# Three more weight groups projected from a rounded and a remainder part, split on GpSimd

## The chip, the cores and the metric

The kernel runs on the eight cores of one Trainium2 chip. Each core does one half of the 256 tokens of one of four batch rows, and needs all 256 tokens of that row for keys and values. The time is that of the slowest core, in microseconds of device time; the median of three runs before the change is 131.32 us (130.21 to 132.15). The engines are named as in the profile: PE (TensorE), DVE (VectorE), ACT (ScalarE), POOL (GpSimd) and SP (SyncE, which here only issues transfers).

## What is computed

One decoder layer with three parts, each followed by a residual sum and a layer norm. Only the first matters for the change:

```
q = (x @ Wq.T) -> 16 heads of 128; k, v = (x @ Wk.T), (x @ Wv.T) -> 8 heads of 128
q, k = rms_norm(q) * q_norm_w, rms_norm(k) * k_norm_w
scores = q @ k.T / sqrt(128), some pairs masked;  probs = softmax(scores)
x = layernorm(x + (probs @ v) @ Wo.T)            # attention
x = layernorm(x + selective_scan(ctx) * silu(x)) # a state space scan over the context, 256 channels, 16 states
x = layernorm(x + ffn(x))                        # ternary weights, squared relu rounded to 8 bits
```

All matrices are float32, x has 256 columns.

## The kernel before

**Groups.** The attention goes in eight groups, one for each key-value head: two query heads, one key head and one value head, so 512 columns of weights. A group's weights are 256 x 512 values and lie in one of four slots of `w_sb` (`RING = 4`, group g in slot g % 4) as 128 partitions x 1024 float32. Each group is a step s of a pipeline over all engines, and their order on every engine is written out by hand:

- PE projects a group for token half t (`project(s, t)`, L1105), turns q and k around (`transpose_qk`, L1132), forms the scores (`scores`, L1146), turns the probabilities around (`transpose_probs`, L1161) and forms the attended values (`attend`, L1179). In step s of the loop at L1254 the order is scores(s), transpose_probs(s-1), project(s+2, 0), transpose_qk(s+1), attend(s-1), project(s+2, 1).
- DVE, in the loop at L950, step s: copy one token half of the projection out of PSUM (`take_qkv`, L754; before or behind the rest of the step), take the row maximum of the scores (`row_max`, L808), scale the key by its inverse norm in place (`take_k(s+1)`, L794: two instructions of 128 x 128, from SBUF to SBUF, at L800), copy half of the turned probabilities (`take_pT`), then one chunk of the state space scan: `input_of` (L339), `scan` (L846) and `output_of` (L857), with `take_kT`, `invert_sums` (L943) and `take_attn` (L837) between them. PE's `transpose_qk(s+1)` waits for `take_k(s+1)`.
- ACT copies the other token half, squares it for the norms (L503), forms the inverse norms (L510, L513), exponentiates the scores (L569), copies q out of PSUM (`take_qT`, L523), and forms the decay factors of the scan (L584) and the sums of the feed-forward weights (L594).
- POOL, in the loop at L474, step s: multiplies the probabilities by the inverse row sums (`normalize`, L451, four instructions at L456) once `invert_sums(s)` of DVE is done; then, if group s+4 is in `SPLIT`, splits its weights; between these it adds up outputs of the scan (`add_y`, L466).

**Split weights.** A group in `SPLIT` (1 to 4 before) is projected from two parts that are declared as rounded float32 (`f32r`). `split_weights(g)` (L436) is two POOL instructions over 128 x 1024: the rounded copy `w_high` (L442), and `w_low = w - w_high` (L445). Group 1 is split by ACT and DVE (L614, L782). Groups 2 and 3 are split ahead of POOL's loop, group 4 behind `normalize(0)`. The parts have two slots, so the split of group g waits until group g-2 is projected (`proj_done`). x is split once in the same way. PE then runs six matmuls for each token half: for each of two chunks of 128 rows, high x high, high x low and low x high (L1120). A group that is not split runs two float32 matmuls for each token half (L1112).

**Transfers.** SP's queue loads par, ctx, xT, the eight groups, then the scan's inputs, `wo_sb`, `x_sb` and last the feed-forward weights in four pieces, which overwrite slots 0 to 3 of `w_sb` (L403 to L408). A piece waits until the group in its slot (4, 5, 6, 7) is no longer needed. That is `weights_read` (L359):

```python
if g in SPLIT:
    weights_split(eng, g)       # w_split >= g - 1: POOL has split the group
else:
    eng.wait_ge(proj_done, (g + 1) * LT)   # PE has projected it
```

Of the kernel before, what the change touches and what calls it, by code (L numbers as in the profile page):

```python
# [8 lines left out]
HEADS, KV_HEADS, HD = 16, 8, 128  # L9
# [29 lines left out]

WHOLE = 1  # L40

SPLIT = range(WHOLE, 5)

CHUNKS_AT = [[], [], [0], [1], [2], [3]]

# [8 lines left out]
def decoder_layer(nc, x, xT, ctxT, params, dt_projT, w_qkvT, w_oT, c_fc, c_projT, out):  # L54
# [13 lines left out]
    with ctx:  # L68
# [283 lines left out]
        def weights_split(eng, g):  # L352

            if g == WHOLE:
                eng.wait_ge(first_split, 2)
            else:
                eng.wait_ge(w_split, g - WHOLE)

        def weights_read(eng, g):  # L359

            if g in SPLIT:
                weights_split(eng, g)
# [52 lines left out]
        def _(pool):  # L415
# [20 lines left out]
            def split_weights(g):  # L436

                pool.wait_ge(w_in[g], 16)
                if g >= WHOLE + 2:

                    pool.wait_ge(proj_done, (g - 1) * LT)
                nc.gpsimd.tensor_scalar(w_parts[0][:, g % 2], w_sb[:, g % RING], 1.0, 1.0, ALU.mult, ALU.mult)\  # L442
                    .then_inc(w_high, 1)
                pool.wait_ge(w_high, g - WHOLE)
                nc.gpsimd.tensor_tensor(w_parts[1][:, g % 2], w_sb[:, g % RING], w_parts[0][:, g % 2].bitcast(f32),  # L445
                                        ALU.subtract).then_inc(w_split, 1)
# [4 lines left out]
            def normalize(s):  # L451

                pool.wait_ge(rsinv_ready, s + 1)
                for t in range(LT):
                    for j in range(REP):
                        last = nc.gpsimd.tensor_scalar(probs[:, s % 2, t, j], probs[:, s % 2, t, j],  # L456
                                                       rsinv[:, s % 2, t * REP + j:t * REP + j + 1], 1.0,
                                                       ALU.mult, ALU.mult)
                last.then_inc(normed, 1)
# [14 lines left out]
            for s in range(STEPS - 2):  # L474
                for k in CHUNKS_AT[s - 1] if s >= 1 else []:
                    add_y(k)
                normalize(s)
                if s + 4 in SPLIT:
                    split_weights(s + 4)
# [619 lines left out]
        def _(pe):  # L1099
# [5 lines left out]
            def project(s, t):  # L1105

                reach(pe, qkv_ready[t], s)
                tokens = slice(t * P, (t + 1) * P)
                if s not in SPLIT:
                    pe.wait_ge(w_in[s], 16)  # L1110
# [291 lines left out]
```

## Time and profile before

| | |
|---|---|
| median of 3 runs | 131.32 us |
| profiled execution, time | 131.74 us |
| its span (slowest core, core 3) | 130.0 us, mean granted TensorE clock 0.937 of full speed |
| the eight cores | spans 127.5 to 130.0 us; clock 0.937 on cores 1, 3 and 5, 0.959 to 0.966 on 0, 2 and 7, 0.973 on 4 and 6 |
| PE busy | 110.3 us (85%) |
| DVE busy | 95.7 us (74%) |
| ACT busy | 93.3 us (72%) |
| POOL busy | 41.5 us (32%) |

The span is the time from the first to the last instruction of the slowest core; 1.74 us of the profiled execution's time lie around it. An engine is busy while an instruction of its own is recorded; an instruction that waits for a resource after it has started counts as busy, so a long duration of an instruction that is elsewhere short is a wait in disguise. The steps s = 0 to 5 of the pipeline lie between 22 and 79 us of the span. Weight loads of PE are listed apart from its matmuls, and one float32 matmul is recorded as two.

### The profile page before, as it was taken

To read this page: it belongs to the slowest core of one execution; us is meant where nothing else is said; L and a number is where in the kernel's file an instruction comes from. 1 tells how busy PE (TensorE), PEld (TensorE's weight loads), DVE (VectorE), ACT (ScalarE), POOL (GpSimd) and SP (SyncE) were. 2 spreads that over 40 slices of the span, in tenths; PEclk is the share of its full clock that TensorE was granted. 3 is DMA by queue.
4 is the path that set the end of the run, shared out by engine and by line. 5 is a ranking of instruction groups with operands and counts; after the bars stand their busy time and mean duration, and the time that the engine had idled before them with its cause. 6 is when DMAs were issued, how large, how long until landed. Compare 5 with 4: busy or idle time off the path is not lost. (4 is left out here: it accounts for less than half of the span.)

```text
span 130.0 us, 1946 instructions; the slowest of 8 cores (127.5 to 130.0 us)
## 1 busy us (share of the span) xinstructions
PE 110.3 (85%) x616; PEld 77.8 (60%) x616; DVE 95.7 (74%) x166; ACT 93.3 (72%) x293; POOL 41.5 (32%) x54
## 2 busy tenths in 40 slices
PE   6629966999699999699999998899999996379940
PEld 6514535577467676356555657668878896364720
DVE  0063957754998989998995995696699899745751
ACT  3064457999897999897999979997895851920611
POOL 4201919008724050024055046015306716050000
PEclk9965799999999999999999999999999999955995
DMA  5697066310879779945005004000000000000001
GB/s 104 140 322 265 0 228 256 127 49 0 148 88 363 144 182 374 366 199 161 3 0 161 0 3 159 5 0 0 3 0 0 3 5 0 0 3 5 0 0 40
DMA packets 3835, 12.69 MB, mean 98 GB/s; under 512 B 456, under 2 KB 880, under 8 KB 3696
## 3 DMA queue, kind: packets, MB, share of 16 engines
q1 hardware_dynamic: 3824, 12.55, 32.9%
q8 instruction: 5, 0.08, 0.3%
q14 instruction: 6, 0.05, 0.2%
HBM read 12.40 MB, written 0.16 MB: 97 GB/s over the span
## 5 line engine op out<-in xcount | busy, mean ns | idle before, releaser
L456 POOL TENSOR_SCALAR probs<-probs,rsinv 128x256 f32<-128x256 f32 x24 | 13.0, 560 | 38.2 <-DVE rsinv L943 38.2
L1112 PE MATMUL PA<-w_sb,xT_sb 128*128 128x512 f32 x32 | 17.7, 690 | 3.4 <-DMA w_sb<-in_w_qkvT 3.4
L846 DVE TENSOR_TENSOR_SCAN st<-dA,dBu 128x1024 f32<-128x1024 f32 x8 | 19.2, 2394 | 0.6 <-ACT dA L584 0.4
L569 ACT ACTIVATE probs<-PC,nbias,rinv 128x256 f32<-128x256 f32 x32 | 17.7, 565 | 1.3 <-DVE nbias L817 0.7
L1152 PE MATMUL PC<-kT,qT 128*128 128x256 f32 x64 | 17.9, 402 | 0.1
L503 ACT ACTIVATE square<-qkv 128x128 bf16<-128x128 f32 x48 | 14.3, 302 | 4.7 <-DVE qkv L758 4.5
L1211 PE MATMUL PA<-wo_sb,attnT 128*128 128x256 f32 x64 | 15.0, 380 | 0.0
L1103 PE MATMUL PD<-warm 128*128 128x128 bf16 x176 | 13.5, 247 | 1.0 <-DVE warm L749 1.0
L584 ACT ACTIVATE dA<-dt,A 128x255 f32<-128x255 f32 x32 | 13.8, 509 | 0.8 <-DVE st L846 0.8
L1103 PEld LDWEIGHTS PD<-warm 128*128 128x128 bf16 x176 | 12.7, 113 | 1.6 <-DVE warm L749 1.0
L1112 PEld LDWEIGHTS PA<-w_sb,xT_sb 128*128 128x128 f32 x32 | 6.8, 225 | 11.0 <-issue 11.0
L1211 PEld LDWEIGHTS PA<-wo_sb,attnT 128*128 128x128 f32 x64 | 11.9, 190 | 2.5 <-issue 1.0
L466 POOL TENSOR_TENSOR y_acc<-y_acc,prod 128x512 f32<-128x512 f32 x6 | 9.7, 1616 | 11.3 <-DVE prod L857 11.3
L1152 PEld LDWEIGHTS PC<-kT,qT 128*128 128x128 f32 x64 | 10.2, 191 | 5.1 <-issue 1.4
L1192 PE MATMUL PD<-pT,qkv 128*128 128x512 f32 x28 | 13.2, 593 | 0.0
L822 DVE TENSOR_REDUCE PB<-PC 128x4 f32<-128x1024 f32 x7 | 8.6, 1231 | 4.3 <-PE PC L1154 4.2
L1142 PE MATMUL PB<-ident,qkv 128*128 128x128 f32 x48 | 6.7, 276 | 4.1 <-DVE qkv L800 4.1
L1142 PEld LDWEIGHTS PB<-ident,qkv 128*128 128x128 f32 x48 | 5.3, 142 | 6.8 <-issue 6.6
L503 ACT ACTIVATION_READ_ACCUMULATOR square<-qkv 128x1 f32 x48 | 9.2, 191 | 0.0
L1120 PE MATMUL PA<-w_high,xT_high 128*128 128x512 f32 x16 | 8.0, 497 | 0.9 <-DVE qkv L758 0.9
L800 DVE TENSOR_SCALAR qkv<-qkv,rinv 128x128 f32<-128x128 f32 x14 | 5.5, 435 | 4.4 <-ACT rinv L513 4.3
L339 DVE TENSOR_TENSOR dBu<-du,b_all 128x1024 f32<-128x1024 f32 x7 | 8.5, 1217 | 0.1
(159 smaller groups left out, 212.2 us busy)
## 6 DMA issues: line engine op xcount, KB each, us to landing
w_sb<-in_w_qkvT SPq DMA_DIRECT2D x8, 512.0 KB, 6.3
b_all<-b_scratch SPq DMA_DIRECT2D x4, 512.0 KB, 10.5
wo_sb<-in_w_oT SPq DMA_DIRECT2D x1, 2048.0 KB, 19.2
c_all<-c_scratch SPq DMA_DIRECT2D x4, 256.0 KB, 10.2
w_sb<-in_c_fc SPq DMA_DIRECT2D x2, 512.0 KB, 12.0
w_sb<-in_c_projT SPq DMA_DIRECT2D x2, 512.0 KB, 4.6
xT_sb<-in_xT SPq DMA_DIRECT2D x1, 256.0 KB, 5.1
x_sb<-in_x SPq DMA_DIRECT2D x1, 256.0 KB, 19.1
```

The costliest lines, as they stand in the source:

```text
L456: last = nc.gpsimd.tensor_scalar(probs[:, s % 2, t, j], probs[:, s % 2, t, j], rsinv[:, s % 2, t * REP + j:t * REP + j + 1], 1.0, ALU.mult ...
L466: nc.gpsimd.tensor_tensor(y_acc[:, k % DC], y_acc[:, k % DC], prod[:, k % 2], ALU.add)\
L503: last = nc.scalar.activation(square[:, t, j], qkv[:, s % 3, t, j * HD:(j + 1) * HD], ACT.Square, accum_out=ssq[:, s % 2, r:r + 1])
L569: last = nc.scalar.activation(probs[:, s % 2, t, j], PC[:, t, j * L:(j + 1) * L], ACT.Exp, bias=nbias[:, s % 2, k:k + 1], scale=rinv[:, s ...
L584: last = nc.scalar.activation(dA[:, k % 2, n, 1:], dt[:, i, 1:], ACT.Exp, scale=A[:, i, q * SN + n:q * SN + n + 1])
L846: nc.vector.tensor_tensor_scan(st[:, :, :].rearrange("p n l -> p (n l)"), dA[:, k % 2].rearrange("p n l -> p (n l)"), dBu[:, k % 2].rearra ...
L1103: nc.tensor.matmul(PD[:, 1, 0:P], warm[:, :], warm[:, :], start=True, stop=True)
L1112: last = nc.tensor.matmul(PA[:, t, :], xT_sb[:, c, tokens], w_sb[:, s % RING, c], start=(c == 0), stop=(c == HC - 1))
L1142: last = nc.tensor.transpose(dst[:, t * P:(t + 1) * P], qkv[:, s % 3, t, j * HD:(j + 1) * HD], ident[:, :])
L1152: nc.tensor.matmul(PC[:, t, j * L:(j + 1) * L], qT[:, j * L + t * P:j * L + (t + 1) * P], kT[:, :], start=True, stop=False)
L1192: last = nc.tensor.matmul(PD[:, 0, :], qkv[:, s % 3, c, (REP + 1) * HD:], pT[:, c], start=(c == 0), stop=(c == LT - 1))
L1211: last = nc.tensor.matmul(PA[:, t, 0:HID], attnT[:, h, tokens], wo_sb[:, h], start=False, stop=(h == HEADS - 1))
```

## The change

One line. `KV_HEADS` is 8, so `SPLIT` is 1 to 7:

```diff
-SPLIT = range(WHOLE, 5)
+SPLIT = range(WHOLE, KV_HEADS)
```

What follows from it in the program:

- in POOL's loop, `split_weights(s + 4)` is now run behind `normalize(s)` also for s = 1, 2 and 3, that is for groups 5, 6 and 7: six more POOL instructions over 128 x 1024, each pair with its waits for the group's weights and for the projection of group g-2;
- `project(5..7, t)` takes the branch with six matmuls for each token half (L1120) in place of two float32 ones (L1112), and waits for `w_split` in place of the load;
- SP's loads of the second to fourth feed-forward piece wait for `w_split` of groups 5, 6 and 7, and no longer for the projections of these groups.

## Rows read from the trace of the kernel before

**Rows 1.** Timeline of PE: start us, us, engine, line, operation, out<-in, count [idle before <-releaser].
```profile
44.34 1.88 PE L1192 MATMUL PD<-pT,qkv 128*128 128x512 f32 x4
...
47.44 0.59 PE L1152 MATMUL PC<-kT,qT 128*128 128x256 f32 x2
...
54.01 1.88 PE L1192 MATMUL PD<-pT,qkv 128*128 128x512 f32 x4
...
57.44 0.59 PE L1152 MATMUL PC<-kT,qT 128*128 128x256 f32 x2
```

**Rows 2.** Timeline of PE, 43 to 63 us.
```profile
43.66 0.84 PE L1142 MATMUL PB<-ident,qkv 128*128 128x128 f32 x6
...
53.33 0.85 PE L1142 MATMUL PB<-ident,qkv 128*128 128x128 f32 x6 [1.01 <-DVE qkv L800]
...
59.94 1.09 PE L1175 MATMUL PD<-ident,probs 128*128 128x128 f32 x8 [0.22 <-POOL probs L456]
...
62.59 0.82 PE L1142 MATMUL PB<-ident,qkv 128*128 128x128 f32 x6
```

**Rows 3.** Timeline of DVE, 48 to 72 us.
```profile
48.32 2.29 DVE L846 TENSOR_TENSOR_SCAN st<-dA,dBu 128x1024 f32<-128x1024 f32 x1
50.65 0.69 DVE L857 TENSOR_TENSOR y_acc<-st,c_all 128x512 f32<-128x512 f32 x1
...
52.60 0.47 DVE L800 TENSOR_SCALAR qkv<-qkv,rinv 128x128 f32<-128x128 f32 x2
...
59.76 1.23 DVE L822 TENSOR_REDUCE PB<-PC 128x4 f32<-128x1024 f32 x1 [0.52 <-PE PC L1154]
...
61.11 0.47 DVE L800 TENSOR_SCALAR qkv<-qkv,rinv 128x128 f32<-128x128 f32 x2
...
69.00 1.23 DVE L822 TENSOR_REDUCE PB<-PC 128x4 f32<-128x1024 f32 x1 [1.02 <-PE PC L1154]
...
71.09 0.48 DVE L800 TENSOR_SCALAR qkv<-qkv,rinv 128x128 f32<-128x128 f32 x2 [0.66 <-ACT rinv L513]
```

**Rows 4.** Windows: stretch, length, PE, PEld, DVE, ACT, POOL busy, clock, DMA share, GB/s.
```profile
61.00:75.80 14.80, 14.59 (x60) 8.25 (x59) 12.85 (x23) 14.57 (x47) 3.57 (x5) 1.00 0.15 46
```

**Rows 5.** Timeline of ACT: the copy of q of group 5.
```profile
63.75 0.61 ACT L523 ACTIVATE qT<-PB 128x512 f32<-128x512 f32 x1
```

**Rows 6.** Timeline of POOL: the split of group 4, and two normalizations.
```profile
31.45 1.04 POOL L442 TENSOR_SCALAR w_high<-w_sb 128x1024 fp32r<-128x1024 f32 x1
32.58 2.37 POOL L445 TENSOR_TENSOR w_low<-w_sb,w_high 128x1024 fp32r<-128x1024 f32 x1
38.19 2.35 POOL L456 TENSOR_SCALAR probs<-probs,rsinv 128x256 f32<-128x256 f32 x4 [3.24 <-DVE rsinv L943]
...
57.55 2.33 POOL L456 TENSOR_SCALAR probs<-probs,rsinv 128x256 f32<-128x256 f32 x4 [9.08 <-DVE rsinv L943]
```

**Rows 7.** Timeline of DVE and PE beside the split of group 4, and the next step.
```profile
31.93 1.23 DVE L822 TENSOR_REDUCE PB<-PC 128x4 f32<-128x1024 f32 x1 [1.82 <-PE PC L1154]
...
33.41 1.82 DVE L800 TENSOR_SCALAR qkv<-qkv,rinv 128x128 f32<-128x128 f32 x2
...
35.48 0.85 PE L1142 MATMUL PB<-ident,qkv 128*128 128x128 f32 x6 [1.27 <-DVE qkv L800]
...
40.14 1.02 DVE L896 TENSOR_TENSOR dt<-dt,softplus 128x256 f32<-128x256 f32 x2
...
42.93 0.47 DVE L800 TENSOR_SCALAR qkv<-qkv,rinv 128x128 f32<-128x128 f32 x2
```

**Rows 8.** Timeline of POOL and DVE near 100 us.
```profile
98.51 3.35 POOL L466 TENSOR_TENSOR y_acc<-y_acc,prod 128x512 f32<-128x512 f32 x1 [6.11 <-DVE prod L857]
...
100.83 1.58 DVE L857 TENSOR_TENSOR prod<-st,c_all 128x512 f32<-128x512 f32 x1
```

**Rows 9.** Timeline of PE near the end, and one line of the cores: span, mean granted TensorE clock.
```profile
112.51 0.44 PE L1296 MATMUL PB<-ident,gated 128*128 128x128 f32 x2 [3.12 <-DVE gated L1047]
...
core 4: 128.1 us, clock 0.973
```

## The prediction

> **What bounds the kernel now.** I read the timelines of PE, DVE, ACT and POOL side by side over the steps in which the change acts (30 to 76 us), and asked at each start of PE's `transpose_qk` and each start of DVE's `row_max` which of two inputs came last. There is no single bound; the path moves from engine to engine.
>
> In step 2 the turning of q and k of group 3 starts at 43.66 [rows 2], 0.26 us after `take_k(3)` ends (42.93 + 0.47 = 43.40) [rows 7]; in the earlier step the same wait is 0.25 us (33.41 + 1.82 = 35.23, PE at 35.48) [rows 7]. So PE has no slack against DVE's `take_k` there. In step 3 PE idles 1.01 us at 53.33 for `take_k(4)` [rows 2]: DVE, whose scan of 48.32 stands ahead of it [rows 3], is the bound. In step 4 `row_max` waits 0.52 us for PE at 59.76 [rows 3], while PE had waited 0.22 us for POOL's normalization [rows 2]. `take_k(5)` ends at 61.58 [rows 3] and PE uses it at 62.59 [rows 2]: with the 0.26 us hand-over the slack is 0.75 us. From 61.0 to 75.8 ACT is busy 14.57 of 14.80 us [rows 4] and becomes the bound: `take_k(6)` waits for ACT at 71.09, though `row_max(5)` had waited 1.02 us for PE at 69.00 [rows 3]. Behind that everything hangs on that chain.
>
> **What the change saves: PE time, nearly all of it beside the path.** `attend` and `project(·, 1)` together last 47.44 - 44.34 = 3.10 us with six matmuls on parts and 57.44 - 54.01 = 3.43 us with float32 [rows 1]. So a token half saves 0.33 us, and six of them 2.0 us of PE work. By halves: `project(5,0)` lies ahead of the idle 1.01 us, so nothing. `project(5,1)` brings `row_max(4)` forward by 0.33 us, but PE's next work waits for POOL anyway [rows 2]. `project(6,0)` and `(6,1)` bring `row_max(5)` forward, but ACT has no hole there [rows 4]. `project(7,0)` and `(7,1)` lie ahead of waits for ACT's inverse norms (such as 71.09 [rows 3]). I book a gain of 0 in an undisturbed pipeline, 0.3 at best, and 2.0 as the bound if I misread all of these.
>
> **What it adds: six POOL instructions, and they hold up DVE.** The split of group 4 is the pattern: 1.04 us and 2.37 us, the second from 1.13 us behind the first's start (31.45, 32.58), its end at 34.95 [rows 6]. Beside it, `row_max` of 31.93 (source in PSUM) took its usual 1.23 us, but `take_k`, which reads and writes SBUF, took 1.82 us from 33.41 and ended at 35.23; elsewhere the pair takes 0.47 [rows 3, 7]. So it stood still until `w_low` ended, and cost 1.35 us. In the other direction, POOL's addition of 98.51 took 3.35 us behind a scan, and the `output_of` issued at 100.83 took 1.58 us in place of 0.69 [rows 3, 8]: POOL waited for the scan, then got its turn first, and DVE waited for POOL. POOL and DVE instructions of these kinds exclude each other for a whole instruction.
>
> The Trainium skill says the same of the mechanism ("SBUF — State Buffer", Who interferes with whom): one port pair is shared, the second to issue blocks until the first finishes, and a reduction or an instruction with its only source in PSUM is exempt. It also says that who issued first decides. By that, the key scaling that starts during `w_low` pays the rest of it, and one that starts ahead of it pays nothing. It speaks against the change, and the trace agrees (1.82 against 0.47 us).
>
> *Group 5, behind `normalize(1)`*, which ends at 38.19 + 2.35 = 40.54 [rows 6]. With the pattern's offsets `w_low` runs from 41.7 to 44.0, and `take_k(3)`, issued at 42.93 [rows 7], ends at 44.5: 1.1 late. DVE's last two additions to dt, with two SBUF inputs each, run from 40.14 to 41.16 [rows 7] and exclude `w_high` too; the first goes ahead of it and the second behind it, which moves `w_low` to 42.2 to 44.6 and gives 1.65. I take 1.5, nearer the second, since normalization and additions already overlap. PE has no slack here, so the step is 1.5 late.
>
> *Group 6, behind `normalize(2)`*, which ended together with the start of the scan of 48.32. So `w_high` waits for the scan, then runs (as in rows 8) ahead of `output_of`, then `output_of`, then `w_low`, and `take_k(4)` behind it. From the scan's end (50.61) to the end of `take_k(4)` that is 1.04 + 0.69 + 2.37 + 0.47 = 4.57 us, where before it was 53.07 - 50.61 = 2.46 [rows 3, 6]. The order of `w_high` and `output_of` doesn't change that sum. `row_max` (1.23) fits beside `w_low`. Late by 2.1 more; DVE is the bound, so all of it counts. Bounds: 1.0 (one of the two waits alone, of `w_high`'s length) and 2.4 (the full `w_low` on top).
>
> *Group 7, behind `normalize(3)`*, which ends at 57.55 + 2.33 = 59.88 [rows 6]. `w_low` ends 3.5 behind that, at 63.4 in the clock of before; `take_k(5)`, due at 61.11 or 0.33 earlier, has at least its second instruction behind it, so its end moves from 61.58 to 63.7: 2.1. PE's slack of 0.75 leaves 1.35 there; q is turned by 62.59 + 0.82 = 63.41, and ACT takes it at 63.75 [rows 2, 5], so ACT has another 0.34: 1.0 is left. DVE by itself comes to 2.1 - 1.02 = 1.1 and PE to 1.35 - 0.33 = 1.0 at `row_max(5)`. The three agree: 1.0. Bounds 0 (DVE slips ahead of `w_low`) and 1.35.
>
> Sum: 1.5 + 2.1 + 1.0 - 0 = 4.6 us. From 61 us on the full ACT carries it, and I know of no hole behind 76 us that takes it back; nothing else of the change lies there.
>
> **What costs nothing.** The splits come in time for the projections: about 44.6, 56.4 and 67 for groups whose first halves PE reaches past 52, 64 and 74 in the delayed schedule. Their waits for `proj_done` of group g-2 are long met when POOL gets there, and normalizations (s = 2 to 4) start well behind the split ahead of them, as DVE is late too. Cover gone, each would show as PE idle ahead of L1120. SP's loads of feed-forward pieces two to four no longer wait for projections and start earlier, in the same order in the queue behind the same `wo_sb` load; their readers on ACT had no hole in [rows 4] and so weren't waiting for them: nothing gained. A transfer that crowds out another would have to touch the loads ahead of them, which are older in the same queue.
>
> **Against the median.** The sum is made against the profiled execution: 131.74 + 4.6 = 136.3. This execution is 0.4 above the median of 131.32, so for the median it is 135.9; I say 136.0.
>
> **Rivals.**
> 1. *Exclusion costs only in part.* `take_k` slips ahead of `w_low` in a step, or the scan order is kinder: the lower bounds, 1.1 + 1.0 + 0 = 2.1, give 133.4. For it: 0.1 us of shift decides whether an instruction is before or behind. Against: `w_low` is 2.4 us wide, and it misses in none of the three steps as drawn. 0.13.
> 2. *The clock falls.* In step 3 PE's idle becomes 1.01 + 0.33 + 2.1 = 3.4 us. Near the end PE idles 3.12 us in core 3 [rows 9], whose mean clock is 0.937; core 4, at 0.973, has one stretch at the low level (1.2 GHz) fewer and ends 130.0 - 128.1 = 1.9 us earlier [rows 9]. Here part of it would lie beside the waits for `w_low`. Price up to 1.9: 137.8. 0.17. The Trainium skill ("TensorE: Matmul & The Clock Gate", What's actually happening) says that the clock follows recent activity, which leaves this open.
> 3. *Not slower: the waits vanish under other slack.* If `take_k` isn't on the path in steps 2 to 4, only the saving is left, between 0 and 2.0: 129.3 to 131.3. It decides at the point where PE's idle ahead of `transpose_qk` doesn't grow. Against it: PE waited 1.27 us at 35.48 for exactly this [rows 7]. 0.08, of which 0.03 lands below 128.7.
>
> **Chances and range.** Forecast 0.62, rival 1 0.13, rival 2 0.17, rival 3 0.08. A measurement of this kernel can tell about 2%, 2.6 us, from no change: 128.7 and 133.9 are the limits. Faster 0.03 (out of rival 3), same 0.05 from rival 3 and 0.10 from rival 1, the rest, 0.82, slower. The range takes in rival 1's 133.4 and rival 2's 137.8: 133.4 to 137.9; outside are rival 3 and small parts of the others. The forecast's own range is 134.5 to 137.
>
> **What would show each step.** `take_k` (L800) of groups 3, 4 and 5 at 1.5 us or more for the pair in place of 0.47; `output_of` (L857) of the first chunk at 1.6 in place of 0.69, with `w_high` of group 6 at some 3 us; PE idle ahead of `transpose_qk` of about 1.5, 3.4 and over 1 us, released by L800. PE's busy time falls by 2 us. The granted clock between 50 and 70 us says whether rival 2 came. Wrong would be a `row_max` slowed by the splits, or L1120 waiting for `w_low`, or a span that grows while L800 stays at 0.47.

## The result, and the profile after

The changed kernel takes 135.17 us (median of 5 runs, 133.32 to 135.82), the kernel before 131.55 us beside it (5 runs, 130.21 to 132.15). The ratio is 1.021 with a 95% interval of 1.011 to 1.031: slower, by 3.6 us in the medians; whether by more than 2% stays open. The forecast was 136.0 us, in a range of 133.4 to 137.9. In many runs below one die was slower as a whole; ratios leave such runs out, and single cores are only read where nothing of that shows (undisturbed cores, below).

The profiled execution has a span of 133.3 us (before 130.0), again in core 3. DVE's timeline first: start, length, engine, line, operation, tiles [idle before <-releaser].

```profile
39.86 1.86 DVE L896 TENSOR_TENSOR dt<-dt,softplus 128x256 f32<-128x256 f32 x2
41.64 1.22 DVE L822 TENSOR_REDUCE PB<-PC 128x4 f32<-128x1024 f32 x1
...
42.97 1.27 DVE L800 TENSOR_SCALAR qkv<-qkv,rinv 128x128 f32<-128x128 f32 x2
...
49.16 2.30 DVE L846 TENSOR_TENSOR_SCAN st<-dA,dBu 128x1024 f32<-128x1024 f32 x1
51.49 1.36 DVE L857 TENSOR_TENSOR y_acc<-st,c_all 128x512 f32<-128x512 f32 x1
...
54.11 1.22 DVE L800 TENSOR_SCALAR qkv<-qkv,rinv 128x128 f32<-128x128 f32 x2
...
63.30 1.23 DVE L822 TENSOR_REDUCE PB<-PC 128x4 f32<-128x1024 f32 x1 [1.36 <-PE PC L1154]
...
64.65 1.44 DVE L800 TENSOR_SCALAR qkv<-qkv,rinv 128x128 f32<-128x128 f32 x2
...
74.54 0.48 DVE L800 TENSOR_SCALAR qkv<-qkv,rinv 128x128 f32<-128x128 f32 x2 [0.66 <-ACT rinv L513]
```

The pair at L800 (`take_k` of groups 3, 4 and 5), 0.47 us each in [rows 3, 7], takes 1.27, 1.22 and 1.44 us; the first `output_of` (L857) 1.36 in place of 0.69, the dt additions 1.86 in place of 1.02. `row_max` (L822), with its source in PSUM, keeps its 1.2 us. POOL's timeline shows what runs meanwhile:

```profile
40.24 1.20 POOL L442 TENSOR_SCALAR w_high<-w_sb 128x1024 fp32r<-128x1024 f32 x1
41.53 2.44 POOL L445 TENSOR_TENSOR w_low<-w_sb,w_high 128x1024 fp32r<-128x1024 f32 x1
...
49.29 3.02 POOL L442 TENSOR_SCALAR w_high<-w_sb 128x1024 fp32r<-128x1024 f32 x1
52.40 2.65 POOL L445 TENSOR_TENSOR w_low<-w_sb,w_high 128x1024 fp32r<-128x1024 f32 x1
...
62.31 1.04 POOL L442 TENSOR_SCALAR w_high<-w_sb 128x1024 fp32r<-128x1024 f32 x1
63.43 2.38 POOL L445 TENSOR_TENSOR w_low<-w_sb,w_high 128x1024 fp32r<-128x1024 f32 x1
```

In core 3 every long pair at L800 ends 0.27 to 0.28 us behind a `w_low`: 44.24 against 43.97, 55.33 against 55.05, 66.09 against 65.81. And the `w_high` of 49.29 (3.02 us in place of 1.04) stands behind the scan of 49.16, as drawn. On PE the turning of q and k idles for each of them, where in [rows 2] only that of 53.33 did, by 1.01 us:

```profile
44.50 0.84 PE L1142 MATMUL PB<-ident,qkv 128*128 128x128 f32 x6 [0.98 <-DVE qkv L800]
...
55.59 1.51 PE L1142 MATMUL PB<-ident,qkv 128*128 128x128 f32 x6 [2.76 <-DVE qkv L800]
56.90 2.86 PE L1192 MATMUL PD<-pT,qkv 128*128 128x512 f32 x4
...
66.35 0.85 PE L1142 MATMUL PB<-ident,qkv 128*128 128x128 f32 x6 [0.81 <-DVE qkv L800]
```

The matmuls of 55.59 and 56.90 are longer than their like: the clock fell behind that idle. Windows of the same core (stretch, length, busy times, and third from the end the granted clock, where 0.50 is 1.2 GHz):

```profile
54.00:56.00 2.00, 0.41 (x2) 0.44 (x3) 1.97 (x5) 1.77 (x7) 1.05 (x1) 0.86 0.43 173
56.00:58.00 2.00, 2.00 (x8) 1.48 (x7) 1.92 (x3) 1.38 (x4) 0.00 (x0) 0.50 0.91 193
58.00:60.00 2.00, 2.00 (x5) 0.96 (x5) 2.00 (x3) 1.53 (x5) 0.01 (x1) 0.79 0.34 80
```

**One measure for all runs.** The stretch from the start of `take_k(2)` to that of `take_k(6)` is 71.09 - 33.41 = 37.68 us before [rows 3, 7], and 37.64 to 37.68 in all eight cores. After, it is 74.54 - 33.12 = 41.42 in core 3 and 41.04 to 41.21 in the others. That is 3.4 to 3.7 us, the whole loss: counted from the same start, `take_k(7)` and the last scan of core 3 stand 3.7 us later as well (its span grew by 3.3, since the stretch began 0.3 us earlier in it). It is read to 0.1 us, where the time of a run scatters by 1 to 2 us with the clock in its last 20 us.

By step, core 3 before and after: from the start of the stretch to the end of `take_k(3)` 9.99 and 11.12 us (+1.13); from there to the end of `take_k(4)` 9.67 and 11.09 (+1.42). For group 5 core 0 is plainer, whose clock did not fall:

```profile
63.62 2.61 DVE L800 TENSOR_SCALAR qkv<-qkv,rinv 128x128 f32<-128x128 f32 x2
...
72.59 1.23 DVE L822 TENSOR_REDUCE PB<-PC 128x4 f32<-128x1024 f32 x1 [0.19 <-PE PC L1154]
...
74.69 0.48 DVE L800 TENSOR_SCALAR qkv<-qkv,rinv 128x128 f32<-128x128 f32 x2 [0.67 <-ACT rinv L513]
```

There its end moves by 1.95 us more (10.46 after the last end, before 8.51), of which 1.01 is given back by the start of `take_k(6)`: +0.94. Most of that, 0.83 us, is the wait of `row_max` for PE, 0.19 in place of 1.02; `take_k(6)` itself still waits for ACT, 0.67 us before its start. Together 3.49.

### The profile page after: what moved, and what is told of

Read it like the earlier page. It is cut to its first block and busy times, and to the rows that moved or that the text cites. A ratio compares the mean times of both kernels' runs of the same rounds, so it can differ in the third digit from the quotient of the medians.

```text
span 133.3 us, 1979 instructions; the slowest of 8 cores (129.4 to 133.3 us)
## 1 busy us (share of the span) xinstructions
PE 110.1 (83%) x628; PEld 81.0 (61%) x628; DVE 99.7 (75%) x166; ACT 93.8 (70%) x293; POOL 53.9 (40%) x60
## 5 line engine op out<-in xcount | busy, mean ns | idle before, releaser
L445 POOL TENSOR_TENSOR w_low<-w_sb,w_high 128x1024 fp32r<-128x1024 f32 x6 | 14.7, 2442 | 0.5
L1120 PE MATMUL PA<-w_high,xT_high 128*128 128x512 f32 x28 | 14.1, 505 | 0.8 <-DVE qkv L758 0.8
L1192 PE MATMUL PD<-pT,qkv 128*128 128x512 f32 x28 | 14.1, 631 | 0.0
L1142 PE MATMUL PB<-ident,qkv 128*128 128x128 f32 x48 | 7.4, 295 | 7.6 <-DVE qkv L800 7.6
L442 POOL TENSOR_SCALAR w_high<-w_sb 128x1024 fp32r<-128x1024 f32 x6 | 9.0, 1492 | 11.0 <-DMA w_sb<-in_w_qkvT 8.2
L1142 PEld LDWEIGHTS PB<-ident,qkv 128*128 128x128 f32 x48 | 5.8, 153 | 9.9 <-issue 9.8
L800 DVE TENSOR_SCALAR qkv<-qkv,rinv 128x128 f32<-128x128 f32 x14 | 8.1, 616 | 4.6 <-ACT rinv L513 4.6
L822 DVE TENSOR_REDUCE PB<-PC 128x4 f32<-128x1024 f32 x7 | 8.6, 1229 | 3.5 <-PE PC L1154 3.4
L1120 PE MATMUL PA<-w_high,xT_low 128*128 128x512 f32 x28 | 11.0, 395 | 0.0
L1120 PE MATMUL PA<-w_low,xT_high 128*128 128x512 f32 x28 | 11.0, 391 | 0.0
```

Of the source, the lines that this page charges most:

```text
L1120: last = nc.tensor.matmul(PA[:, t, :], xT_parts[i][:, c, tokens], w_parts[j][:, s % 2, c], start=(n == 0), stop=(n == len(pairs) - 1))
L1142: last = nc.tensor.transpose(dst[:, t * P:(t + 1) * P], qkv[:, s % 3, t, j * HD:(j + 1) * HD], ident[:, :])
L1192: last = nc.tensor.matmul(PD[:, 0, :], qkv[:, s % 3, c, (REP + 1) * HD:], pT[:, c], start=(c == 0), stop=(c == LT - 1))
```

## The experiments

The theory: GpSimd's splits hold a port pair that some VectorE instructions need, and the waits in `take_k` and `output_of` are the loss. Rivals: the six-matmul form, the earlier loads, the fallen clock.

**POOL alone: the splits without the matmuls.**

```diff
-                if s + 4 in SPLIT:
+                if s + 4 < KV_HEADS:
                     split_weights(s + 4)
...
             else:
+                if g > WHOLE:
+                    eng.wait_ge(w_split, g - WHOLE)
                 eng.wait_ge(proj_done, (g + 1) * LT)
```

(against the kernel before). 

> GpSimd splits groups 5 to 7 as in the changed kernel, but TensorE projects them in float32 from the whole weights; the three feed-forward loads wait for both. Measure: the stretch from the start of take_k of group 2 to the start of take_k of group 6 (33.41 to 71.09 = 37.7 us before; 41.4 us in the changed kernel). Theory (GpSimd's splits and VectorE's SBUF instructions exclude each other): the stretch is 41.2 to 41.8 and the ratio to before 1.02 to 1.03, with no help from the matmuls. Rival (the six-matmul form, or the earlier loads, cost the time): 37.7 and a ratio of 1.00.

Measured: ratio 1.031 (1.018 to 1.045, from two runs against three). DVE of core 1:

```profile
33.53 1.84 DVE L802 TENSOR_SCALAR qkv<-qkv,rinv 128x128 f32<-128x128 f32 x2
43.38 1.27 DVE L802 TENSOR_SCALAR qkv<-qkv,rinv 128x128 f32<-128x128 f32 x2
54.50 1.23 DVE L802 TENSOR_SCALAR qkv<-qkv,rinv 128x128 f32<-128x128 f32 x2
63.77 2.52 DVE L802 TENSOR_SCALAR qkv<-qkv,rinv 128x128 f32<-128x128 f32 x2
74.73 0.48 DVE L802 TENSOR_SCALAR qkv<-qkv,rinv 128x128 f32<-128x128 f32 x2 [0.32 <-ACT rinv L515]
```

The stretch is 41.20 here and 41.2 to 41.5 in the six undisturbed cores, the same as with the whole change, and the same waits stand in it. So the six-matmul form isn't needed for the loss; nor are the earlier loads, which here still wait for the projections.

**PE alone: the matmuls without the splits.**

```diff
-                if s not in SPLIT:
+                if s < WHOLE:
                     pe.wait_ge(w_in[s], 16)
...
-                    weights_split(pe, s)
+                    weights_split(pe, min(s, SPLIT[-1]))
```

> TensorE projects groups 5 to 7 with six matmuls, but from the parts of groups 3 and 4, which are not rewritten (so the values of these groups are not the right ones); GpSimd does nothing more than before and the loads wait as before. Theory: the saving of 0.33 us a token half lies beside other waits: stretch 37.4 to 37.7 us, ratio 0.995 to 1.00. Rival 1 (the saving counts in full): stretch and time 1.5 to 2.0 us shorter, ratio 0.985. Rival 2 (this form costs the time): stretch 41 us, ratio 1.02.

This kernel leaves out the parts of groups 5 to 7: PE does the work of the change on the parts of groups 3 and 4, and the results of these groups are not the right ones.

Measured: no ratio with an interval; the stretch is 37.64 to 37.69 in the six undisturbed cores, before 37.64 to 37.68. Core 4:

```profile
53.40 0.85 PE L1142 MATMUL PB<-ident,qkv 128*128 128x128 f32 x6 [1.34 <-DVE qkv L800]
```

```profile
59.50 1.23 DVE L822 TENSOR_REDUCE PB<-PC 128x4 f32<-128x1024 f32 x1 [0.19 <-PE PC L1154]
...
68.42 1.23 DVE L822 TENSOR_REDUCE PB<-PC 128x4 f32<-128x1024 f32 x1 [0.69 <-PE PC L1154]
...
71.12 0.48 DVE L800 TENSOR_SCALAR qkv<-qkv,rinv 128x128 f32<-128x128 f32 x2 [1.27 <-ACT rinv L513]
```

PE's idle ahead of 53.40 grew from 1.01 [rows 2] to 1.34: `project(5,0)`'s 0.33 us went there. `row_max` waits 0.33 us less for PE at each of the two places (0.52 and 1.02 in [rows 3]), and DVE waits 0.61 us longer for ACT at 71.12, 1.27 in place of 0.66. The saving is real and is worth nothing, as the prediction's second part has it.

**One group, and two groups, more.**

```diff
-SPLIT = range(WHOLE, 5)
+SPLIT = range(WHOLE, 6)     # the other run: range(WHOLE, 7)
```

> Only group 5 is split in addition to groups 1 to 4. Theory: take_k of group 3 ends 1.1 us later and all behind it follows, less at most 0.3 us: stretch 38.5 to 38.8 us, ratio 1.006 to 1.009. Rival (a cost of the whole, such as a slower clock or an overloaded GpSimd, and not one for each split): stretch 37.7.

> Groups 5 and 6 are split in addition. Theory: 1.1 and 1.4 us: stretch 40.0 to 40.2 us in cores whose clock stays at the high level. In cores whose clock falls behind TensorE's idle of 2.8 us ahead of the turning of group 4, no split of group 7 is there to cover the slower matmuls, so if the clock costs what it seems to (row_max of step 4 waited 1.36 us for TensorE in core 3 of the changed kernel), their stretch is 41.0 to 41.6. Rival (the clock costs nothing here either): 40.1 in all cores. Ratio 1.017 to 1.03.

Measured: with group 5 the stretch is 38.76, 38.78, 38.82 and 38.58 us in the four undisturbed cores: +1.1. With groups 5 and 6 it is 40.19 and 40.21 in cores 3 and 4, whose clock was kept, 41.24 in core 2 and 42.45 in core 5, where it fell. Neither run gave a ratio with an interval. So the splits add 1.1, 1.4 and, with the last, 0.9 us. Cores 4 and 5 of the run with two groups, in windows and in DVE's `row_max` of step 4:

```profile
core 4: us, PE busy (x) PEld busy (x) DVE busy (x) ACT busy (x) POOL busy (x), PEclk, DMA share, GB/s
...
54.00:62.00 8.00, 6.06 (x28) 4.09 (x28) 7.78 (x13) 6.06 (x21) 3.23 (x5) 1.00 0.80 282
```

```profile
62.00 1.23 DVE L822 TENSOR_REDUCE PB<-PC 128x4 f32<-128x1024 f32 x1 [0.19 <-PE PC L1154]
```

```profile
core 5: us, PE busy (x) PEld busy (x) DVE busy (x) ACT busy (x) POOL busy (x), PEclk, DMA share, GB/s
...
54.00:62.00 8.00, 6.48 (x15) 4.08 (x16) 7.10 (x10) 5.96 (x20) 3.06 (x5) 0.57 0.38 96
```

```profile
64.55 1.23 DVE L822 TENSOR_REDUCE PB<-PC 128x4 f32<-128x1024 f32 x1 [1.36 <-PE PC L1154]
```

**The idle filled,** to see the clock by itself, with all splits and with those to group 6:

```diff
+                if s == 3:
+                    keep_warm(40, PB[:, 0, 0:P])
                 transpose_qk(s + 1)
```

> The changed kernel with 40 small matmuls of TensorE (some 2.3 us, into a bank nobody reads then) ahead of the turning of group 4, where it idles 2.8 us. Theory: the clock stays at the high level from 50 to 62 us in every core, and the stretch from the start of take_k of group 2 to that of group 6 stays at 41.1 to 41.2 us, as in the cores of the changed kernel whose clock did not fall: the split of group 7 covers what slower matmuls cost. The time falls by 0.2 us at most. Rival (the clock's fall is a part of the 3.6 us): the time falls by 1 us or more against the changed kernel.

> Groups 5 and 6 split as in the run with SPLIT to 6, with the same 40 small matmuls. There the stretch was 40.2 us in cores whose clock was kept and 41.2 and 42.5 in two cores where it fell for a shorter and a longer stretch. Theory (uncovered, the clock's fall costs 1.0 to 2.3 us): with the idle filled, all undisturbed cores show 40.1 to 40.3 and no low clock between 50 and 62 us. Rival (something else sets these two cores apart): some still show 41 or more.

Measured: with all splits no undisturbed core's clock fell between 50 and 62 us, and the stretch stayed at 40.9 to 41.15 us; in the changed kernel it was 41.1 to 41.2 where the clock was kept (cores 0, 2, 7) and 41.0 to 41.4 where it fell (1, 3 to 6). With splits to group 6 all eight cores show 39.99 to 40.23, none 41 or more. Both are as the theory has it; no ratio with an interval came out of either. So a fallen clock costs 1.0 to 2.3 us by itself, and 0 to 0.3 where the split of group 7 makes DVE wait until the same moment anyway: in core 3 of the changed kernel `row_max` waited 1.36 us for slow matmuls, and `take_k(5)` behind it then waited only 1.44 - 0.47 = 0.97 us for `w_low`, in core 0 2.61 - 0.47 = 2.14.

**`take_k` in a form that doesn't wait.**

```diff
-                    last = nc.vector.tensor_scalar(k, k, rinv[:, s % 2, r:r + 1], None, ALU.mult)
+                    last = nc.vector.tensor_scalar(k, k, rinv[:, s % 2, r:r + 1], None, ALU.mult, ALU.add,
+                                                   accum_out=ksum[:, t:t + 1])
```

> The changed kernel, with VectorE's take_k written as a tensor_scalar that also writes the sum of its result into a spare tile. Theory (the wait is for a port pair that the plain SBUF-to-SBUF tensor_scalar takes and GpSimd holds): this form has one SBUF tensor input and, by the Trainium skill (SBUF - State Buffer, Who interferes with whom), doesn't enter a two-port mode, so it doesn't wait: take_k lasts 0.5 to 1.0 us for the pair in every group, 1.2 to 2.6 nowhere. What is left is the dt additions (0.3 us) and output_of against w_high and w_low (0.7 us): from the start of take_k of group 2 to that of group 6 some 38 to 39 us instead of 41.2. Rival (any VectorE instruction that touches SBUF waits for GpSimd): 41.2 to 42 and waits as before.

> The kernel before with the same form of take_k. Theory: the 1.35 us wait of take_k of group 2 for the split of group 4 is gone, less some 0.3 us a group for the slower form where take_k is on the path: stretch 36.4 to 37.0 in place of 37.7, time 0.5 to 1 us less than before (ratio 0.992 to 0.997). Rival (that wait wasn't on the path): stretch 37.7 to 38.5, ratio 1.00 or above.

Measured in the changed kernel: ratio to the kernel before 0.997 (0.993 to 1.001), stretch 38.07 to 38.27 us. Core 1, with POOL's split of group 6 below it:

```profile
41.78 1.21 DVE L904 SCALAR_TENSOR_TENSOR du<-dt,par,u 128x128 f32<-128x128 f32 x1
...
48.92 0.79 DVE L859 TENSOR_TENSOR y_acc<-st,c_all 128x512 f32<-128x512 f32 x1
...
50.96 0.34 DVE L801 TENSOR_SCALAR_CACHE_REDUCE qkv<-qkv,rinv 128x128 f32<-128x128 f32 x1
51.23 0.08 DVE L801 DVE_READ_ACCUMULATOR qkv<-qkv,rinv 128x1 f32 x1
51.23 0.34 DVE L801 TENSOR_SCALAR_CACHE_REDUCE qkv<-qkv,rinv 128x128 f32<-128x128 f32 x1
...
52.10 2.06 DVE L340 TENSOR_TENSOR dBu<-du,b_all 128x1024 f32<-128x1024 f32 x1
```

```profile
50.70 2.38 POOL L446 TENSOR_TENSOR w_low<-w_sb,w_high 128x1024 fp32r<-128x1024 f32 x1
```

`w_low` still runs over `take_k`, and `take_k` no longer notices: 0.61 us a pair in every group. Two waits have moved on, to instructions with two SBUF inputs: the first product for du (L904) takes 1.21 in place of 0.34 us behind the `w_low` of group 5, and `input_of` (L340) 2.06 in place of 1.2 behind that of group 6. The Trainium skill ("SBUF — State Buffer", Who interferes with whom) exempts a `tensor_scalar` that writes an accumulator and counts two SBUF inputs in; the rows agree (0.34 us beside `w_low`, and 1.21 and 2.06). With this one line the kernel that splits all groups is level with the kernel before.

In the kernel before the same line brings the stretch to 36.84 to 36.96 us, 0.7 less. So between two kernels with this line the splits cost 38.15 - 36.93 = 1.2 us, and without it 41.2 - 37.7 = 3.5: two thirds of the loss go with the waits in `take_k`. What is left shows in longer instructions with two SBUF inputs: the dt additions and `output_of` without the line, the product for du and `input_of` with it. The line in the kernel before was run again, for an interval on the time:

> The kernel before with take_k in the form that also writes a sum, again, to get an interval on its time beside the kernel before. By its traces the stretch is 36.9 in place of 37.7 us and no split costs take_k a wait. Theory: the 0.7 us reach the end: ratio 0.993 to 0.996. Rival (later waits take them back): 0.998 or above.

The stretch was 36.8 to 37.1 us again. Its undisturbed runs took 131.22 us and 129.26 us, the kernel before beside them 131.57 and 133.02 us in the second comparison and mostly 131.8 to 132.1 in the first. Too few for a ratio: 0.7 us in the stretch are shown, 0.7 us in the time are likely and not shown. It is the only version here that may beat both kernels.

**One group less than before.**

```diff
-SPLIT = range(WHOLE, 5)
+SPLIT = range(WHOLE, 4)
```

> One group fewer is split than before (1 to 3): the change in the other direction. Theory: take_k of group 2 no longer waits 1.35 us; projecting group 4 in float32 costs 0.33 us twice, at a place where TensorE is on the path: stretch 36.9 to 37.1 us, time 0.6 us less than before, ratio 0.993 to 0.998. Rival (splitting is good up to group 4): stretch 37.7 or more, ratio 1.00 or above.

Measured: 0.9998 (0.995 to 1.005), stretch 37.4 to 37.6. A miss: `take_k(2)` took 0.48 us and `take_k(3)` ended 1.0 us earlier, but at the start of `take_k(4)` 0.07 us of that were left. PE was the later one now: in core 4 it began the turning of group 3 at

```profile
43.15 0.82 PE L1142 MATMUL PB<-ident,qkv 128*128 128x128 f32 x6
```

though `take_k(3)` had ended at 42.24 (41.76 + 0.48), behind POOL's normalization and a float32 `project(4,0)`. I had put 1.35 and 0.66 us on one path; how PE's later arrival divides between the normalization and the projection was not tried. So the split of group 4 is worth neither gain nor loss.

**`w_low` in four pieces,** in the changed kernel:

```diff
-                nc.gpsimd.tensor_tensor(w_parts[1][:, g % 2], w_sb[:, g % RING], w_parts[0][:, g % 2].bitcast(f32),
-                                        ALU.subtract).then_inc(w_split, 1)
+                for c in range(HC):
+                    for h in range(2):
+                        cols = slice(h * GW // 2, (h + 1) * GW // 2)
+                        last = nc.gpsimd.tensor_tensor(w_parts[1][:, g % 2, c, cols], w_sb[:, g % RING, c, cols],
+                                                       w_parts[0][:, g % 2, c, cols].bitcast(f32), ALU.subtract)
+                last.then_inc(w_split, 1)
```

> The changed kernel with each GpSimd w_low instruction cut into four of 128 x 256 (some 0.6 us each). Theory (who comes second waits for the rest of one instruction, not for a share of the bandwidth): VectorE gets in between two pieces, so no take_k waits more than 0.6 us for each of its two instructions, and the stretch is 37.5 to 39.5 us. Rival (GpSimd's total work is what VectorE pays, however cut): stretch 41 us, take_k 1.2 to 2.6 us as before.

Measured: 1.011 (1.005 to 1.016), stretch 39.9 to 41.2 in seven cores and 42.2 in one whose clock fell for longer. DVE and one window of core 3, whose clock fell:

```profile
40.05 1.44 DVE L804 TENSOR_SCALAR qkv<-qkv,rinv 128x128 f32<-128x128 f32 x2
...
51.35 1.46 DVE L804 TENSOR_SCALAR qkv<-qkv,rinv 128x128 f32<-128x128 f32 x2
...
60.86 1.23 DVE L826 TENSOR_REDUCE PB<-PC 128x4 f32<-128x1024 f32 x1 [1.36 <-PE PC L1158]
...
62.20 1.45 DVE L804 TENSOR_SCALAR qkv<-qkv,rinv 128x128 f32<-128x128 f32 x2
```

```profile
54.00:62.00 8.00, 8.00 (x32) 5.09 (x31) 6.33 (x8) 5.46 (x21) 4.62 (x7) 0.79 0.27 70
```

The same of core 7, the only one whose clock was kept:

```profile
61.35 1.23 DVE L826 TENSOR_REDUCE PB<-PC 128x4 f32<-128x1024 f32 x1 [0.20 <-PE PC L1158]
...
62.84 0.97 DVE L804 TENSOR_SCALAR qkv<-qkv,rinv 128x128 f32<-128x128 f32 x2
```

```profile
54.00:62.00 8.00, 6.22 (x29) 4.24 (x30) 7.80 (x11) 6.43 (x26) 3.42 (x7) 1.00 0.71 282
```

DVE does get in between pieces: no pair waits more than 1.1 us, so 0.5 for each instruction. But the pair has two, and each pays one piece. In core 3 that is 0.97 and 0.99 us for groups 3 and 4 (1.44 and 1.46 less 0.47), more than the 0.80 and 0.75 behind a whole `w_low` (1.27 and 1.22 less 0.47). Only group 7's wait is shorter where the clock is kept, 0.50 in core 7 in place of the 2.14 of core 0 above, and with it the cover for a fallen clock is gone: the stretch is 39.9 us in core 7 and 40.8 to 42.2 in the seven whose clock fell. So where the clock is kept the pieces take off 1.2 us, and the clock takes most of it back. The bound on a wait held, my stretch of 37.5 to 39.5 did not, in any core. The rival isn't right either: group 7's pair has no 2.6 us any more.

## Why the prediction was right, and where its sizes were off

- **What bounds the kernel.** Held: no slack of PE against `take_k(3)` (0.98 us of idle appears there), DVE the bound in step 3, ACT carrying the loss from 61 us on.
- **The saving of 0.** Shown by the matmuls alone: stretch unchanged, each 0.33 us found in a wait. But PE's busy time did not fall by 2 us (110.3 to 110.1) in core 3, whose matmuls were slower for a while; in core 0, whose clock did not fall, it went from 108.9 to 107.5.
- **Group 5, 1.5 us.** Measured 1.13, the lower bound. `w_high` came behind the first dt addition, as drawn, but `w_low` hardly waited for the second: it took 2.44 us from 41.53, where 2.37 is its own duration, and ended at 43.97.
- **Group 6, 2.1 us.** Measured 1.42, and this is the term that was furthest off. The order was right; the sum of durations was not. From the scan's end to that of `take_k(4)` it gave 4.57 us, the trace has 55.33 - 51.46 = 3.87. Durations overlap where one instruction takes over from another: from each end to the next it is 0.85 us for `w_high`, 0.54 for `output_of`, 2.20 for `w_low` and 0.28 for the pair, each 0.15 to 0.19 less than its own duration (1.04, 0.69, 2.37, 0.47).
- **Group 7, 1.0 us.** Measured 0.94 where the clock was kept, with the split of 2.14 us of wait into what counts and what slack takes as worked out.
- **Sum.** 4.6 against 3.5 in the stretch; 136.0 against 135.17 us. The time looks closer than the loss does, 0.8 us off and not 1.0, as the kernel before came out 0.2 us above the median of the forecast (131.55 and 131.32).
- **The signs.** Those of the waits all came, but smaller than named: in core 3 `take_k` took 1.27, 1.22 and 1.44 us (named: 1.5 or more), `output_of` 1.36 (1.6), PE idled 0.98, 2.76 and 0.81 us (1.5, 3.4 and over 1). `w_high` of group 6 is as named (3.02 us).
- **Rivals.** The partial exclusion (2.1 us) stayed out, and so did the one without a loss: PE's idle grew ahead of all three turnings. The clock fell in five of eight cores, behind 1.01 + 0.33 + 1.42 = 2.76 us of idle, and cost at most 0.3 us. Its price of 1.9 is near what it costs by itself (measured 1.0 to 2.3), but it was wrong in this place, since the split of group 7 covered it.

## What to carry to other kernels

Work given to a lightly used GpSimd isn't free for VectorE: look in the trace for VectorE instructions with two SBUF inputs, or plain SBUF-to-SBUF scalings, that are on the path while it runs, and for a duration that is elsewhere much shorter. One pair of short instructions can carry two thirds of the loss, and a change of its form may be cheaper than moving the work. A saving on an engine is worth what the idle behind it doesn't take: ask at each place who is waited for next.

## What the runs showed of the hardware

- A 128 x 128 float32 scaling from SBUF to SBUF with an accumulator output takes 0.34 us, the pair 0.61 us in place of 0.47, and doesn't wait for GpSimd.
- Where DVE waits for a GpSimd instruction, it ends some 0.2 us sooner behind it than its own duration says (0.27 us for a pair of 0.47).
- TensorE's granted clock fell to 1.2 GHz in five of eight cores behind an idle of 2.76 us in the middle of the work (granted 0.86, 0.50 and 0.79 in the three windows of core 3 shown); in the other three cores it stayed at 2.4 GHz behind an idle of the same length (2.74 to 2.77 us). 40 small matmuls in the idle kept it at 2.4 GHz in all undisturbed cores.
